# Fewer row-sum products in half 1, unit 0's gates in four loads, and VectorE on the last tile

### What does this kernel compute?

```python
x = _layernorm(x + _L0_attn_ref(x, L0_attn_t))      # causal convolution of 1024 steps with 512 taps, by FFT
x = _layernorm(x + ffn(x, layer 0))
x = _layernorm(x + _L1_attn_ref(x, ...))            # decaying complex recurrence along time
x = _layernorm(x + ffn(x, layer 1))

def ffn(x):                                         # C = H = 128, 8 experts, 2 of them chosen for each token
    shared_out = _swiglu(fx @ w_shared_in) @ w_shared_out
    probs = jax.nn.softmax(fx @ w_gate + gate_bias, axis=-1)
    top_val, top_idx = jax.lax.top_k(probs, 2)
    wdense = zeros.at[arange(S)[:, None], top_idx].add(top_val)
    hid = _swiglu(fx @ w1_shared)
    return shared_out + sum(wdense[:, e:e + 1] * (hid @ w2[e]) for e in range(8))
```

### What does the change do?

Half 1's sums `S` = E - D/2 and `T` = x3 - F/2 are formed on VectorE, so that `add_rows` needs two products for each of four targets where it had five or three. Unit 0's gates are loaded in four transfers of two experts. The last of the 128 token tiles gets its square sum and its scaling on VectorE, with epsilon as an extra column. Further: one filter block starts after an earlier constant, turns of channels and gates stand inside transform blocks, one inverse block is multiplied in two pieces, ScalarE makes one scaled identity where it made three, and in slot 3 the squares of the third norm are moved into slot 4, behind which some copies and GpSimd's turn of the state change places.

```diff
 FWD = ["d06", "E", "s15", "d15", "H", "v3", "A", "v1", "v5", "F", "Fm", "Fp", "v21", "v20", "v41", "v40"]
-FWD1 = [*FWD[:FWD.index("v5") + 1], "F", "low", "high", "v00", "v01"]
+FWD1 = [*FWD[:FWD.index("v5") + 1], "F", "S", "low", "high", "v00", "v01"]
...
-ROW_SUMS = {
-    2: ((("E", 1.0), ("s15", 0.5), ("x7", 0.5), ("D", -0.5), ("x3", -1.0)), (("d15", 1.0), ("x7", 1.0), ("d24", 1.0))),
-    4: ((("E", 1.0), ("x3", 1.0), ("s15", -0.5), ("x7", -0.5), ("D", -0.5)), (("d15", 1.0), ("x7", 1.0), ("d24", -1.0))),
-}
+ROW_SUMS = {2: ((("S", 1.0), ("T", -1.0)), (("G", 1.0), ("d24", 1.0))), 4: ((("S", 1.0), ("T", 1.0)), (("G", 1.0), ("d24", -1.0)))}
...
+SPLIT = 3
...
-        FWD_AT = {name: 12 + i for i, name in enumerate((
-            "Fm", "Em", "Fp", "Ep", "s15", "d15", "d06", "d24", "H", "B", "F", "G", "E", "D", "A", "C", "x3"))}
+        FWD_AT = [{name: 12 + i for i, name in enumerate(names)} for names in (
+            ("Fm", "Em", "Fp", "Ep", "s15", "d15", "d06", "d24", "H", "B", "F", "G", "E", "D", "A", "C", "x3"),
+            ("S", "Em", "T", "Ep", "s15", "d15", "d06", "d24", "H", "B", "E", "D", "F", "G", "A", "C", "x3"))]
...
-        UNITY = {1.0: ident[:], -1.0: filt[:, 0], 0.5: filt[:, 1], -0.5: filt[:, 2]}
+        UNITY = {1.0: ident[:], -1.0: filt[:, 0]}
...
+            def spread_rows(n, r, g, first_, count, done):
+
+                first_row = (g * EXPERTS + first_) * TILES
+                rows = gates[r, first_row:first_row + count * TILES].rearrange("a c -> (a c)")
+                target = wbc[n % 2][:, first_:first_ + count]
+                sp.dma_start(target.rearrange("p e c -> p (e c)"), rows.partition_broadcast(P)).then_inc(done, 16)
+
             def spread_part(n, r, g, part):
 
-                first_row = (2 * g + part) * HALF_EXPERTS * TILES
-                rows = gates[r, first_row:first_row + HALF_EXPERTS * TILES].rearrange("a c -> (a c)")
-                target = wbc[n % 2][:, part * HALF_EXPERTS:(part + 1) * HALF_EXPERTS]
-                sp.dma_start(target.rearrange("p e c -> p (e c)"), rows.partition_broadcast(P)).then_inc(
-                    spread_done[n % 2][part], 16)
+                if n == 0:
+                    for pair in (2 * part, 2 * part + 1):
+                        spread_rows(n, r, g, 2 * pair, 2, first_spread[pair])
+                    return
+                spread_rows(n, r, g, part * HALF_EXPERTS, HALF_EXPERTS, spread_done[n % 2][part])
...
+                    for piece, q in itertools.product(range(pieces), range(2)):
+                        at = slice(piece * HALF // pieces, (piece + 1) * HALF // pieces)
                         rows = prod[i % 2][q][:, o * HALF:(o + 1) * HALF] if k == 0 else source[q]
-                        last_ = mm(target, matrices[:, slots[2 * o + q], :], rows, start=(q == 0), stop=(q == 1))
+                        last_ = mm(target[:, at], matrices[:, slots[2 * o + q], :], rows[:, at], start=(q == 0), stop=(q == 1))
...
-                        rows = xy[:, 1, X_ORDER.index(7)] if name == "x7" else tile_at(1, FWD_AT[name])
-                        last_ = mm(ps[SUMMED.index(k)][:, o * HALF:(o + 1) * HALF], UNITY[factor_], rows,
+                        last_ = mm(ps[SUMMED.index(k)][:, o * HALF:(o + 1) * HALF], UNITY[factor_], tile_at(1, FWD_AT[1][name]),
                                    start=(n == 0), stop=(n == len(terms) - 1))
...
             keep_running(6)
+            pe.wait_ge(fwd_made, 2)
+            filter_block(2)
             pe.wait_ge(fwd_made, 4)
-            filter_block(2)
             filter_block(3)
             transform_block(0, "f", 0)
             transform_block(0, "f", 1)
...
             pe.wait_ge(inv_made, 4)
-            for i in range(BLOCKS):
+            transform_block(0, "i", 0, pieces=2)
+            for i in range(1, BLOCKS):
...
-            pe.wait_ge(unity_made, 3)
+            pe.wait_ge(unity_made, 1)
             pe.wait_ge(z_kept, 12)
-            pe.wait_ge(fwd_step[1], after(FWD, "A"))
+            pe.wait_ge(fwd_step[1], after(FWD1, "S"))
             add_rows(2)
-            add_rows(4, lambda: channels(1, 0))
-            transform_block(1, "f", 3)
+            add_rows(4)
+            transform_block(1, "f", 3, lambda: channels(1, 0))
             shared_gate(0)
             channels(1, 1)
             shared_up(0)
...
-            turn_gates(0)
-            transform_block(1, "i", 3)
+            transform_block(1, "i", 3, lambda: turn_gates(0))
             transform_block(1, "i", 4)
             hidden_routed(0)
-            transform_block(1, "i", 5)
-            hidden_shared(1)
+            transform_block(1, "i", 5, lambda: shared_gate(1))
+            shared_up(1)
             hidden_routed(1)
...
                     if n == LATE + 1:
+                        means3(n - 4)
+                    if n in (SPLIT + 1, LATE + 1):
                         squares3(n - 4)
...
-                    squares3(n - 3)
+                    means3(n - 3)
+                    if n != SPLIT:
+                        squares3(n - 3)
...
-            for scale in (-1.0, 0.5, -0.5):
-                run(UNITY[scale], ident[:], ACT.Copy, scale=scale).then_inc(unity_made, 1)
+            run(UNITY[-1.0], ident[:], ACT.Copy, scale=-1.0).then_inc(unity_made, 1)
...
+            keep_inverse(1, 4)
             table_products(4)
-            keep_inverse(1, 4)
             silu(0, 1)
             table_products(5)
+            silu(1, 0)
             table_products(6)
             keep_inverse(1, 5)
-            silu(1, 0)
             halve_sums()
...
+            last_squares()
+            last_normalise()
+            act.wait_ge(last_normed, 1)
             act.dma_start(out_dram[:, BATCH - 1, 1, PART_AT[1]:TILES], home(LAST, PART_AT[1], TILES - PART_AT[1])).then_inc(stored, 16)
...
+            def last_roots():
+
+                at = slice(0, PART_AT[1])
+                pool.wait_ge(squared, LAST + 1)
                 tt(ve[LAST % 2][:, at], ssq[LAST % 2][:, at], eps[:, at], ADD).then_inc(pool_ve, 1)
-                pool.wait_ge(pool_ve, LAST + part + 1)
-                if part == 0:
-                    pool.wait_ge(normed, LAST - 1)
+                pool.wait_ge(pool_ve, LAST + 1)
+                pool.wait_ge(normed, LAST - 1)
                 tt(rs[LAST % 2][:, at], ve[LAST % 2][:, at], half_neg[:, at], ALU.pow).then_inc(pool_rs, 1)
+                at = slice(PART_AT[1], TILES)
+                pool.wait_ge(last_squared, 1)
+                tt(rs[LAST % 2][:, at], ssq[LAST % 2][:, at], half_neg[:, at], ALU.pow).then_inc(pool_rs, 1)
...
+                if n == SPLIT:
+                    turn_state(n - 2)
+                    root3(n - 3)
+                    return
...
+                if piece == 1 and half:
+                    tt(at("F", "G"), at("s15", "d15"), twice(x[7]), ADD).then_inc(step, 1)
+                    dve.wait_ge(step, after(FWD1, "F"))
+                    stt(at("S", "T"), at("D", "F"), -0.5, at("E", "x3"), MUL, ADD).then_inc(step, 1)
                 if piece == 2 and half:
-                    tt(at("F"), at("s15"), x[7], ADD).then_inc(step, 1)
                     tt(at("Em"), at("E"), at("D"), ADD).then_inc(step, 1)
-                    dve.wait_ge(step, after(FWD1, "F"))
                     tt(at("Ep"), at("F"), at("x3"), ADD).then_inc(step, 1)
...
-                    if e % HALF_EXPERTS == 0:
-                        dve.wait_ge(spread_done[n % 2][e // HALF_EXPERTS], 16 * (n // 2 + 1))
+                    if n == 0 and e % 2 == 0:
+                        dve.wait_ge(first_spread[e // 2], 16)
+                    if n and e % HALF_EXPERTS == 0:
+                        dve.wait_ge(spread_done[n % 2][e // HALF_EXPERTS], 16 * (n // 2 + n % 2))
...
+            def last_inputs():
+
+                y = tiles(last_y[0][:])[:, 0:PART_AT[1]]
+                nc.vector.memset(last_sum[:, P:P + 1], float(np.sqrt(P * EPS))).then_inc(summed, 1)
+                dve.wait_ge(y_ready, LAST + 1)
+                tt(y, y, home(LAST, 0, PART_AT[1]), ADD).then_inc(summed, 1)
+                t = PART_AT[1]
+                dve.wait_ge(y_ready, LAST + PARTS)
+                tt(last_sum[:, 0:P], last_y[1][:, t * P:(t + 1) * P], last_tile(t), ADD).then_inc(summed, 1)
+                dve.wait_ge(summed, LAST + 3)
+                dve.wait_ge(pool_ve, LAST - 1)
+                stt(last_square, last_sum, 1.0 / P, last_sum, MUL, MUL, accum_out=ssq[LAST % 2][:, t:t + 1]).then_inc(last_squared, 1)
+
+            def last_rows():
+
+                t = PART_AT[1]
+                dve.wait_ge(pool_rs, LAST + 2)
+                ts_(last_tile(t), last_sum[:, 0:P], rs[LAST % 2][:, t:t + 1], None, MUL).then_inc(last_normed, 1)
```

More of the change, by code:

```diff
@@ L1 @@
+import itertools
 import numpy as np
@@ L319, in build @@
         last_y = [ps[4], ps[5]]
+        last_sum, last_square = xT[0][:, 0:P + 1], xT[1][:, 0:P + 1]
         def routed_ps(n):
@@ L358, in build @@
```

(56 more changed lines are left out.)

### Where does the old version spend its time?

The page is one execution under the profiler, slowest core; times in us unless marked ns, Lnnn a source line. Parts: engine busy times, 40 slices in busy tenths (PEclk is TensorE's granted clock), DMA queues, the critical chain, the costliest instruction groups (busy, mean ns, idle before and its releaser), DMA issues.

```text
span 275.6 us, 5356 instructions
## 1 busy us (share of the span) xinstructions
PE 268.0 (97%) x1811; PEld 223.6 (81%) x1811; DVE 221.8 (80%) x475; ACT 173.5 (63%) x614; POOL 162.0 (59%) x239
## 2 busy tenths in 40 slices
PE   8999999999999999999999999999999999999993
PEld 8898888777688786968887879797969696977993
DVE  4999999998878859898987999689968575955811
ACT  2439477657538869768857795689667766441333
POOL 4989966694898765647794679557963120110112
PEclk9999999999999999999999999999999999999999
DMA  7990000004995000870392049104920692098102
GB/s 206 402 244 20 1 2 0 0 0 178 421 428 207 0 2 4 310 302 0 97 416 106 2 136 422 59 0 161 426 71 0 225 393 75 5 405 280 44 3 74
DMA packets 14874, 42.23 MB, mean 153 GB/s; under 512 B 1792, under 2 KB 9600, under 8 KB 10752
## 3 DMA queue, kind: packets, MB, share of 16 engines
q1 hardware_dynamic: 14560, 41.83, 40.3%
q10 hardware_dynamic: 288, 0.07, 0.1%
HBM read 39.53 MB, written 2.36 MB: 152 GB/s over the span
## 4 chain that ended last, share of the span: by engine, by line
PE 69%; DVE 16%; POOL 6%; ACT 3%; DMA 2%; issue 2%; SPq 1%; POOLq 0%; DVEq 0%; ACTq 0%
PE ps L667 37%; PE ps L609 8%; PE ps L640 5%; PE ps L663 5%; PE ps L653 4%; PE ps L534 3%; PE ps L562 3%; DMA third<-in_fwd 2%; DVE second L1464 2%; DVE stats L1532 1%; PE ps L571 1%; PE ps L492 1%; DVE third L1656 1%; PE ps L584 1%; POOL second L1207 1%
## 5 line engine op out<-in xcount | busy, mean ns | idle before, releaser
L667 PE MATMUL ps<-w_out,third 128*128 128x128 f32 x704 | 89.3, 275 | 0.0
L667 PEld LDWEIGHTS ps<-w_out,third 128*128 128x128 f32 x704 | 83.8, 192 | 0.2 <-DVE third L1656 0.2
L1656 DVE TENSOR_TENSOR third<-ps,first 128x512 f32<-128x512 f32 x88 | 54.3, 681 | 4.6 <-DMA first<-gates 4.4
L905 ACT ACTIVATE first<-ps 128x512 f32<-128x512 f32 x32 | 19.2, 600 | 25.2 <-PE ps L609 14.8
L1256 POOL TENSOR_TENSOR ve<-ssq,eps 128x4 f32<-128x4 f32 x15 | 3.0, 202 | 48.8 <-ACT xy L937 48.7
L609 PE MATMUL ps<-xT,w_sin 128*128 128x512 f32 (+1 forms) x76 | 31.0, 533 | 0.0
L667 PE MATMUL ps<-w_out,second 128*128 128x128 f32 x192 | 26.7, 275 | 0.0
L663 PEld LDWEIGHTS ps<-w_out,first 128*128 128x128 f32 x128 | 20.5, 191 | 6.7 <-issue 6.7
L663 PE MATMUL ps<-w_out,first 128*128 128x128 f32 x128 | 24.7, 275 | 0.0
L667 PEld LDWEIGHTS ps<-w_out,second 128*128 128x128 f32 x192 | 24.0, 192 | 0.0
L534 PE MATMUL ps<-second,third 128*128 128x256 f32 x96 | 22.2, 381 | 0.0
(11 more groups left out here) (246 smaller groups left out, 603.5 us busy)
## 6 DMA issues: line engine op xcount, KB each, us to landing
first<-gates SPq DMA_DIRECT2D x32, 1024.0 KB, 8.0
out<-xy SPq DMA_DIRECT2D x7, 256.0 KB, 3.9
xy<-in_L_attn_x SPq DMA_DIRECT2D x2, 512.0 KB, 6.9
w_out<-in_L_ffn_w SPq DMA_DIRECT2D x2, 512.0 KB
third<-in_inv SPq DMA_DIRECT2D x1, 896.0 KB, 8.1
xy<-in_L_attn_x SPq DMA_DIRECT2D x2, 384.0 KB, 7.5
third<-in_fwd SPq DMA_DIRECT2D x2, 256.0 KB, 4.5
third<-in_fwd SPq DMA_DIRECT2D x1, 384.0 KB, 6.4
```

The source lines that it names most:

```text
L667: last_ = mm(target[:, at], hs[(EXPERTS * n + e) % 16][:, at], w_out[l][:, 1 + e], start=False, stop=(e == EXPERTS - 1))
L905: run(sil[kind], gate_ps[:], ACT.Silu).then_inc(silu_done, 1)
L1656: tt(hs[(EXPERTS * n + e) % 16], rows[:], wbc[n % 2][:, e], MUL).then_inc(scaled, 1)
```

### What were the times without the change?

| | before |
|---|---|
| device time, median of 3 runs | 278.74 us (277.57 to 278.94) |
| profiled execution, its own time | 277.75 us |
| its span in the profile | 275.6 us |
| PE busy | 268.0 us (97%) |
| DVE busy | 221.8 us (80%) |
| ACT busy | 173.5 us (63%) |
| POOL busy | 162.0 us (59%) |
| chain that ended last, by engine | PE 69%, DVE 16%, POOL 6%, ACT 3%, DMA 2% |

### What was expected?

TensorE was taken to bound the kernel from unit 0 on, with VectorE as full before it; gains of 0.8 + 0.6 + 0.3 = 1.7 us from 278.7 us gave 277.0 us, range 275.2 to 279.0 us.

### Did it help?

Slower: a run takes 0.72% more time than it did.

The changed kernel is slower: 280.03 us median (279.74 to 280.48) against 278.52 us (277.01 to 278.94) of the kernel before, six runs each. The ratio is 1.0072 with a 95% interval of 1.0052 to 1.0093. In a second set of runs it took 280.49 us against 278.27 us, a ratio of 1.0064 (1.0040 to 1.0089). The ratios are estimated from all runs of a set and differ a little from the quotient of the two medians.

A forecast was written before the change was run, and what follows sets the result against it.

The forecast's parts named there:

- eight products fewer free 3.4 us of TensorE: Row sums before unit 0: sixteen products take 6.9 us, eight fewer free 3.4 us, most of it expected to become waiting.
- the gates come 0.6 us later: Path to unit 0's gates: VectorE's added work costs some 0.9 us, the earlier filter block gives back about 0.3 us.
- the first tile ends 0.8 us earlier: Unit 0's first expert tile: first gate pair loaded 1.2 us sooner, gates 0.6 us later, some turns unwaited: about 0.8 us gained.
- in slot 4, 0.6 us goes: Slot 4: TensorE's 0.55 us wait for the logits goes once the third norm's squares move behind them; 0.6 us gained.
- the end is 0.3 us shorter: Chain from 271.33 us: VectorE's steps are shorter and one GpSimd step of 0.19 us goes; 0.3 us gained.
- strongest way to the other side: Gates delayed by VectorE's 0.9 us, last pair no sooner, moved squares cost 1 us in slots 4 and 5: 280.0 us.
- Slower by over 0.5%: Whole kernel: the outcome of a time over 0.5% above the kernel before, chance 0.09.

The follow-up runs named there:

- with slots 3 and 4 put back: The changed kernel with ScalarE's squares of the third norm back in slot 3 and GpSimd's old order back: 279.03 us, ratio 1.0029 to the kernel before.

### Why was the prediction wrong?

The prediction was 277.0 us, 1.7 us faster; measured were 280.0 us, 1.5 us slower by the medians. The two profiled executions lie 2.0 us apart (277.75 and 279.75 us), and the steps below are read from them.

**The main cause of the measured outcome is that the new way of forming half 1's row sums gives VectorE more to do ahead of unit 0's gates.** One operation more and one twice as wide stand on that path: added alone to the kernel before, they cost 1.1 us (279.36 us), and in the changed kernel unit 1 begins 1.09 us later than before. With the old row sums put back alone, the kernel took 277.97 us, 2.1 us below the changed one and level with the kernel before. The profiles divide the 2.1 us: the gates are ready 1.2 us sooner, and their write to DRAM takes 1.57 us instead of 2.59. That shorter write is no part of the loss against the kernel before, where it took 2.84 us. Half as many products on TensorE gave nothing, since TensorE then stood still for 2.8 us until the first rows of half 1 were normalised. Behind that the granted clock was 0.72 in one profile of the changed kernel and 0.50 in another (1.2 GHz, half of the full 2.4 GHz, for a part or all of 46 to 52 us). From the first channel turn to the gates it took 16.4 us at 0.72, as at 1.00, and 17.0 us at 0.50, so the low clock adds 0.6 us where it lasts.

**The second cause is GpSimd's order in slot 3.** It turned the state before it took the third norm's root, so the normalised rows came late and TensorE waited 1.11 and 0.57 us. With the old order put back alone the kernel took 278.72 us, 1.3 us less. With both causes put back it took 276.27 us, 2.0 us below the kernel before.

Step by step. The prediction added up 0.8, 0.6 and 0.3 us of gain; the profiles show a loss of 1.09, a loss of 0.88 and nothing.

- That eight products fewer free 3.4 us of TensorE, most of which turns into waiting. The size was right (3.45 us for the eight products that were left, against 6.9 us for sixteen), and so was the waiting. What I left out is that the turn for which it waits, itself on VectorE's path, comes later by VectorE's new work (45.76 for 44.47 us), and that the clock can fall behind the wait.
- That the gates come 0.6 us later: 0.9 us for VectorE, less 0.3 us for the earlier filter block. They came 1.08 us later (62.15 for 61.07 us). VectorE's operations were sized nearly rightly, 1.34 us added (30.34 to 31.68 us) and 0.34 us taken away. The 0.3 us did not arrive: counted from VectorE's first sum, the gates take 53.91 us in the kernel before, and 53.93 us with the earlier filter block and the old row sums.
- That the first tile ends 0.8 us earlier, since the first pair of gates is loaded 1.2 us sooner. **This is the step that failed.** It ended 1.1 us later (the second tile began at 75.95 for 74.86 us). The tile needs all eight gates. From the issue of the first load, scaling began 0.66 us sooner than before, but the last pair, which had landed within 7.0 us of that issue in the kernel before, took 8.24 us, and VectorE waited 0.27 us for it. The eight scalings ended 9.53 us behind the issue for 9.46 before, so that the four loads gained nothing against VectorE's delay.
- That in slot 4, 0.6 us goes. This step failed too, by 1.5 us. The wait of 0.55 us for the logits did go, and the expert tiles stood 1.09 us nearer to the start of slot 4. But I priced ScalarE's part of the edit only, and left GpSimd's new order out. Slots 4 and 5 together took 0.88 us more (0.21 + 0.67) than before.
- That the end is 0.3 us shorter. The last tile's own chain is 0.42 us shorter, 1.61 for 2.03 us, and the end is where it was, 4.3 us after VectorE's last sum. I had left out the store of the three tiles ahead. It is issued 1.61 us after that sum in both kernels, landed 0.2 us ahead of the last tile's before, and now lands last, 2.3 us after its issue (2.1 before).

The prediction's strongest way to the other side ended at 280.0 us: VectorE's 0.9 us delays the gates, the four loads bring the last pair no sooner, and the moved squares hold up slots 4 and 5 by 1 us. The first two came as it says. The third came in size, but not by the squares: with them still moved and GpSimd's order put back, the loss was gone. Slower by over 0.5% had been given a chance of 0.09.

What stays open is why the gates' write takes longer in some kernels. Idle products in TensorE's gap brought the time to 279.15 us, 0.9 us less, with the gates ready at the same time in both profiles; the write was 1.02 us shorter, and unit 1 began 1.02 us earlier. The other executions have no trace, so how much of the 0.9 us is the write and how much the low clock is not shown for them.

### What carries over to other kernels?

Work that is moved from the engine that is busiest on average to another is worth what the path of that stretch says: here TensorE was 97% busy, but ahead of unit 0 VectorE set when the gates were ready, so what TensorE was spared, 3.4 us, turned into waiting, and VectorE's 1.0 us more cost 1.1 us. When an edit changes the order on two engines, price each engine's new order against who waits for it: GpSimd's two swapped steps cost 1.3 us, and ScalarE's moved squares had gained 0.3 us. A load in pieces is judged by its last piece wherever the consumer needs them all: here the first piece came 0.66 us sooner, the last over 1.2 us later.

### What did the runs show of the hardware?

The 64 KB write of the gates to DRAM took two kinds of time. Where a 16 KB load of the instruction queue fell beside it, it took 2.14 to 2.84 us: in the kernel before (2.84), both profiles of the kernel after (2.59, 2.14), and the runs with VectorE's part alone (2.71), with slots 3 and 4 put back (2.43) and with GpSimd's order put back (2.32). Where none fell there, it took 1.57 us in all three: with the row sums put back, with idle products, and with both losses put back. These are the DMA queues in the window from 0.5 us ahead of the write's issue to 0.3 us behind its landing, in the kernel after and in the one with idle products:

```profile
q1 hardware_dynamic: 144, 0.07, 7.3%
q8 instruction: 1, 0.02, 2.0%
```

```profile
q1 hardware_dynamic: 144, 0.07, 9.4%
```

The load is seen at 63.5 to 64 us in the kernel after, at 59 to 60 us with the row sums put back (8 products more), and at 56 to 58 us with idle products (12 more), so in these three it comes earlier the more products TensorE's list has ahead of it. The Trainium skill, Runtime: NRT & Kernel Launch, section Instruction fetch mechanics, says that each engine's sequencer fetches its own program in blocks of 16 KiB. The 14 loads of 0.23 MB in all on that queue agree with it, and so does the load's moving with TensorE's instructions. The load falls beside the six slow writes and beside none of the three fast ones; that it is what delays them was not tried by itself. If it is, some 1.0 us of the effect of the old row sums and of the idle products, and 1.3 us of the gain with both causes put back, is where that load falls, and not what the edit does.

The four loads of 512 KB moved less than the two of 1024 KB. From 1 to 7 us behind the first load's issue it was 344 and 347 GB/s with four (the kernel after, idle products) and 411 and 391 GB/s with two (the kernel before, VectorE's part alone). In that window the kernel after had 552 packets of 3.7 KB on average, and the kernel before 333 of 7.4 KB. In a later stretch, with 1024 KB loads in both, it was 421 and 423 GB/s. Whether the packets or the number of loads makes the difference was not tried.

The granted clock behind a standstill of nearly the same length was not the same in each profile. Between 46 and 52 us it was 0.72 and 0.50 in two profiles of the kernel after (standstills of 2.80 and 2.96 us), 0.52 with GpSimd's order put back (2.95 us), and 1.00 with slots 3 and 4 put back (2.74 us).
